# Six buffers instead of three for the weight rows and sorted rows of layer 2's expert blocks

## The edit

One constant, the number of buffers, goes from 3 to 6. It sizes three lists of tiles (`w1`, `w2`, `x_b`) and their semaphores, and the waits before a gather or a load are for the block six places back instead of three. The lists `xT`, `h` and `y` and the PSUM tiles keep two buffers.

```diff
@@ sorted_experts_stage
     RT = block_rows // P
     W1, W2 = rows1.shape[1], rows2.shape[1]
     LN_COLS = chunks * P + chunks
-    WB = 3
+    WB = 6
     n_blocks = w_row.shape[1]
```

## The program it belongs to

```python
E, D, F = 8, 128, 512
x = input_features.reshape(-1, D)
eid = jnp.argmax(x @ centroids.T, axis=-1)
alpha = jax.nn.sigmoid(jnp.sum(x * centroids[eid], axis=-1, keepdims=True))
xln = xn * ln_g[eid] + ln_b[eid]          # xn: x normalized
for e in range(E):
    h = jax.nn.relu(xln @ w1[e] + b1[e])
    ffn = ffn + onehot[:, e:e + 1] * (h @ w2[e] + b2[e])
out = x + alpha * ffn
```

## Where the time went without the edit

| | |
|---|---|
| median of 3 runs | 2207.02 us (2199.6 to 2208.49) |
| the profiled execution: time, span | 2191.64 us, 2189.9 us |
| granted TensorE clock over the span | 0.901 |
| busy share of the span: TensorE, VectorE, ScalarE, GpSimd | 80%, 54%, 38%, 23% |
| gathers of weight rows, issue to landing | 3.8 us (median of 48) |
| loads of sorted rows, issue to landing | 2.3 us (median of 24, 128 KB each) |

### One profiled run, no edit

One profiled execution on the slowest core, in us unless ns is written; L12 is line 12 of the kernel. 1 busy time (PEld: TensorE's weight loads), 2 busy tenths in 40 slices (PEclk: granted clock), 3 DMA queues, 4 the chain that ended last, 5 costly groups with the idle time before them and its releaser, 6 DMA issues. The chain is left out here.

```text
span 2189.9 us, 45885 instructions
## 1 busy us (share of the span) xinstructions
PE 1745.0 (80%) x18718; PEld 1241.9 (57%) x18718; DVE 1182.9 (54%) x2644; ACT 835.5 (38%) x1485; POOL 494.7 (23%) x539
## 2 busy tenths in 40 slices
PE   4897973899997772389998999999378886679893
PEld 2675552667775662257775666666256665345552
DVE  8554458878761003446753555655576663743433
ACT  6343443355553332124443223332155654332222
POOL 0321015135652335100000000000021110027883
PEclk9899977799998987679999999999699998789997
DMA  1000001400001542100013223222100000224554
GB/s 46 5 3 13 1 5 33 117 3 13 18 14 50 152 133 71 31 1 3 3 31 100 93 95 88 95 93 92 45 1 1 2 2 1 53 87 107 123 106 108
DMA packets 109885, 111.62 MB, mean 51 GB/s; under 512 B 20088, under 2 KB 78968, under 8 KB 109688
## 3 DMA queue, kind: packets, MB, share of 16 engines
q1 hardware_dynamic: 92536, 81.46, 12.3%
q0 software_dynamic: 17152, 27.35, 5.7%
HBM read 89.08 MB, written 24.40 MB: 52 GB/s over the span
## 5 line engine op out<-in xcount | busy, mean ns | idle before, releaser
L2702 DVE TENSOR_TENSOR f2e_prod<-f2e_upp,f2e_silu 128x512 f32<-128x512 f32 x136 | 94.0, 691 | 159.7 <-PE f2e_upp L2624 146.8
L2665 ACT ACTIVATE f2e_silu<-f2e_gatep 128x512 f32<-128x512 f32 x136 | 81.2, 597 | 254.6 <-PE f2e_gatep L2620 254.5
L1809 DVE TENSOR_REDUCE a_tops<-a_top 128x6 f32<-128x768 f32 x128 | 122.3, 955 | 53.9 <-PE a_top L1608 53.2
L1684 ACT ACTIVATE a_probs<-a_score 128x768 f32<-128x768 f32 x128 | 103.7, 810 | 105.4 <-PE a_score L1598 105.4
L2027 POOL MEMSET a_one_of<- 128x128 f32 x1 | 0.2, 204 | 599.7 <-POOLq L69 599.7
L1745 POOL TENSOR_SCALAR_AFFINE_SELECT a_probs<-a_probs 128x512 f32<-128x512 f32 x128 | 81.3, 635 | 173.6 <-ACT a_probs L1684 173.3
L3136 POOL DMA_INDIRECT f_sums<-f3e_scaled,f3e_given x64 | 100.6, 1572 | 31.0 <-issue 17.4
L1572 PE MATMUL a_score<-a_qkT,a_kM 32*128 32x256 f32 x512 | 91.5, 433 | 20.1 <-ACT a_probs L1684 19.5
L3192 ACT ACTIVATE f3e_silu<-f3e_gatep,f3e_w_bias 128x512 f32<-128x512 f32 x64 | 44.0, 687 | 145.4 <-PE f3e_upp L3162 145.4
L1584 PE MATMUL a_top<-a_kM,a_qkT 32*128 32x256 f32 x512 | 97.4, 458 | 2.0 <-DVE a_kM L1831 2.0
L993 DVE TENSOR_REDUCE a2a_tops<-a2a_top 128x6 f32<-128x768 f32 x64 | 61.4, 959 | 67.6 <-PE a2a_top L838 52.9
(11 more groups left out here) (524 smaller groups left out, 4863.7 us busy)
## 6 DMA issues: line engine op xcount, KB each, us to landing
f2e_weight<-f_rows SPq DMA_DIRECT2D x256, 128.0 KB, 2.9
f_rows<-in_f_w SPq DMA_DIRECT2D x2, 2048.0 KB
f3e_w_gate<-in_f_gate SPq DMA_DIRECT2D x16, 256.0 KB, 2.7
f3e_w_up<-in_f_up SPq DMA_DIRECT2D x16, 256.0 KB, 3.2
f3e_w_down<-in_f_down SPq DMA_DIRECT2D x16, 256.0 KB, 3.4
f1e_x<-f_sorted_x SPq DMA_DIRECT2D x24, 128.0 KB, 2.3
f_sorted_y<-f1e_y SPq DMA_DIRECT2D x24, 128.0 KB, 2.0
x_sb<-in_x SPq DMA_DIRECT2D x8, 256.0 KB, 5.1
```

The lines of the kernel that those rows point to most:

```text
L1684: nc.scalar.activation(out, score_ps[:, :, 0:CW].rearrange("p c (a q) -> p c a q", q=P), ACT.Exp, scale=softmax_scale).then_inc(S["exp"], 1)
L1809: nc.vector.tensor_reduce(tops[:, :, lo:lo + 2].rearrange("p a c -> p c a"), banks.rearrange("p c (a k) -> p c a k", k=P), AX.X, ALU.max)\
L2665: nc.scalar.activation(silu[n % 3][:, :], gate_ps[n % 2][:, :], ACT.Silu).then_inc(S["silu"], 1)
L2702: nc.vector.tensor_tensor(prod[n % 2][:, :], up_ps[n % 2][:, :], silu[n % 3][:, :], ALU.mult)\
```

## Timing with the edit

Run time went down by 2.9%.

The changed kernel takes 2147.49 us (median of 4 runs, 2139.8 to 2151.71), the kernel before 2206.22 us beside it (4 runs, 2199.6 to 2208.49). The ratio is 0.9713, with a 95% interval of 0.9683 to 0.9743: 57 to 70 us less, where 41 us were forecast. The profiled execution of the changed kernel took 2139.8 us, with a span of 2138.1 us. In a second comparison 18 runs of the kernel before had a median of 2203.5 us (2190.23 to 2216.2), so between the medians lie 56 to 59 us.

A forecast was written before the change was run, and what follows sets the result against it. A buffer-freeing loop was taken to bound the stage, afterwards TensorE at 3.9 us a block. The stage sum gave up to 46 us, the other way 34.7 plus perhaps 10; forecast 2207 - 41 = 2166 us, range 2153 to 2184.

The forecast's parts named there:

- The main cause: In the stage, gathers wait for the VectorE add of block j-3 to free a buffer; TensorE waits 34.7 us for rows.
- The new limit: With six buffers, TensorE's own work per block remains: 3.9 us, against 2.5 us for GpSimd's two issues.
- The sum for the stage: 24 x 3.9 = 94 us, plus 7 us filling and 4 us slower clock: 105 us against 151, gain up to 46.
- The step that failed: Stage gain counted from removed waiting, 34.7 us, and perhaps 10 us of busy time; 41 us forecast from 2207 us.
- The clock's term: In the stage, a steadier clock was to save perhaps 10 us of TensorE's busy time.
- The term of the waits: In the stage, TensorE's wait for gathered weight rows, 34.7 us, was to go.
- The strongest way in which the change might not have helped: Gathers served one after another; deeper prefetch lengthens landings, 5.8 us stay, about 2210 us; chances: 0.07 within 0.5%, 0.02 slower.
- The forecast share: Transfers' share of the DMA engines in the stage: from 0.47 to about 0.74, costing a little, not a bound.

## Review

### Why the prediction was wrong in its size

**The main cause, rightly named.** It was predicted that TensorE, which works through the blocks in order, waits for gathered weights because the gather for a block may start only when the VectorE add three blocks back has freed a buffer, and that more buffers take this wait off the path. That holds. With six buffers for the weights alone, three for the sorted rows, the kernel took 2150.0 us against 2203.5; with six for the sorted rows alone 2203.7. In the traces TensorE's 11 waits for weights, 34.7 us together, are gone, and the stage went from 150 to 102 us.

**The new limit, rightly named.** TensorE's own work was to set the pace at 3.9 us a block; it does, at 3.73 us (projection to projection, 711.43 to 715.16). The 3.9 us ran from the start of a projection to the end of the multiply down, and the next projection starts 0.17 us before that end (715.16 against 713.38 + 1.95 = 715.33): 24 x 0.17 = 4 us too many. The sum for the stage, 24 x 3.9 plus filling plus some slower clock, was 105 us, and 102 were measured.

**The step that failed: what the waits cost beyond themselves.** The prediction took 34.7 us of waiting and "perhaps 10 us" of clock from one profiled execution, lowered that to 41 us without a reason, and took it from the median of 2207 us. The clock's term is the one that was mis-sized most. After a wait of about 3 us the projection ran at 1.97 us in some pairs of blocks and at up to 3.75 us, TensorE's lower clock level, in others. In the profiled execution the clock had fallen after five of the eleven waits, and that cost 10 us: ten pairs of blocks took 119.1 us, and a pair at the full clock took 10.9. For that execution the 10 us were right; but it took 2191.6 us, 15 us less than the median it was applied to. In an execution of a variant with the same waits (the weights' three buffers kept) the clock had fallen after every one, ten pairs took 136.5 us, and the stage 168 us instead of 150, at a mean granted clock of 0.74 instead of 0.87. With ten spare matmuls ahead of every second block and nothing else changed, the granted clock of the profiled execution was 1.00 from the third block on, and the kernel before went from 2203.5 to 2187.4 us (ratio 0.9922, 0.9893 to 0.9952). So the clock's share is about 17 us at the median (11 to 24 by the interval), not the 10 forecast. The term of the waits was too small as well: at the full clock a pair with a wait took 10.91 us against 7.47 without, so eleven waits cost 11 x 3.44 = 38 us and not 34.7.

**The sum as it should have been.** The 38 us of the waits and the 17 us of the clock are 55 us. The medians lie 56 us apart (2203.5 to 2147.5), just below the interval of the direct comparison (57 to 70 us). The kernel with spare work in the waits says the same in two parts: it lies 2203.5 - 2187.4 = 16 us below the kernel before and 2187.4 - 2147.5 = 40 us above the changed one, and eleven of its pairs at about 11.05 us, against 7.47, are 11 x 3.6 = 39 us. Where in each unprofiled run the clock fell has no trace; the split at the median rests on the medians. Nor is every difference between two executions in this stage: the rest of the kernel took 2033 to 2051 us in the six traces, and two executions whose stages took 102 us each (six buffers for all, and for the weights alone) were 14.6 us apart. The 17 us of the clock at the median against 10 in the profiled execution would put some 7 of the 15 us between the two into the stage, as an estimate; where the others lie is not shown.

The Trainium skill says of this, on the page TensorE: Matmul & The Clock Gate, Part 1: The HAM clock gate, that "the default state is throttled, and activity releases the throttle", and that how many matmuls run slowly at a kernel's start varies from run to run. The traces agree, here in the middle of the kernel: the same projection took 1.97 or 3.75 us after waits of about the same length, and spare activity in the wait kept it at 1.97.

**What did not happen.** The strongest way in which the change might not have helped was that gathers are served one after another, so that a deeper queue only makes each landing later. The median time from issue to landing went from 3.8 to 4.0 us (at most 5.7), while the transfers' share of the DMA engines in the stage rose from 0.47 to 0.68. The forecast share was 0.74. The loads of sorted rows landed later, 3.7 us instead of 2.3, under the new load; they are issued early enough that nobody waits, three buffers or six.

**Depth.** Six are more than needed: four buffers gave 2148.3 us. In the new rhythm, with four buffers, the add that frees a buffer ends 2 x 3.735 - 0.6 = 6.9 us ahead of the projection that needs the next rows (two blocks of 3.735 us, less the 0.6 us by which the add ends after a projection has started). What has to fit in takes 0.3 + 5.8 + 0.66 = 6.7 us: from the add to the issue of the gathers, from there to the start of ScalarE's copy, and from that to the projection. With three buffers the add ends only 3.735 - 0.6 = 3.1 us ahead. The missing 3.6 us agree with the 3.4 us that each pair of blocks lost at the full clock.

### What to carry to other kernels

Work out the lead that a number of buffers gives in the rhythm the kernel would have without the wait, and set it against issue, landing and first use; here the answer jumps between three buffers (3.1 us of lead for 6.7 needed) and four (6.9). Price a short TensorE wait at more than its idle time, since the granted clock may fall after it: here a wait of about 3.2 us cost its pair of blocks 3.4 us where the clock held and 6.3 where it fell (13.77 - 7.47), and how often it fell differed between executions with the same waits. Before a gain read from one profiled execution is taken from a median, ask where the two differ: what lies in the stage that the change acts on adds to the gain, and what lies in the rest of the kernel does not.

### What the runs showed of the hardware that was not expected

- After nearly the same waits (11 times, 34.7 and 33.1 us in all) the lower clock cost ten pairs of blocks 10 us in one execution of the kernel before and 27 us in one of the variant with three weight buffers and six for the rows (119.1 and 136.5 us, against 109 at the full clock). In the second the clock was down after every one of its waits, of 2.9 to 3.2 us each; in the first after five of eleven.
- TensorE work that nobody needs, 2.4 us in every second block, made the kernel before about 17 us faster.
- The loss comes in pairs: in the kernel before two bias adds ended 3.7 us apart (756.85 and 760.59 us), so the gathers of two blocks started close together; one block waited 3.2 us and the next found its weights there. When spare matmuls stood ahead of the even blocks, the wait settled on the even blocks, where it had been on the odd ones.
- At 200 GB/s in the stage, against 136 before, an indirect gather of a block's weight rows took only 0.2 us longer to land.
